# Gated cross-attention with a mixture of experts: ScalarE root, 64-row rope, halved first projection, ScalarE's queue for the first loads

### What is the reference?

```python
# x, ctx_1024: (4, 256, 128); 8 heads of 64; 8 experts with H = 512, top 2
def xattn(x, latents):                  # called with x = ctx_1024, latents = layernorm(x)
    xn = layer_norm(x) * gamma_x + beta_x
    ln = layer_norm(latents) * gamma_l + beta_l
    q  = (ln @ Wq) * scale
    k  = concat([rope_rotate(xn @ Wk), ln @ Wk])   # context keys carry rope, latent keys do not
    v  = concat([xn @ Wv, ln @ Wv])
    return softmax(q @ k.T) @ v @ Wo
# rope_rotate(k) = k * cos + concat([-k[32:], k[:32]]) * sin, over the 64 columns of a head
x = x + tanh(g_xattn) * xattn(ctx_1024, layernorm(x))
x = x + tanh(g_ffn) * top2_moe(layernorm(x))       # softmax router, relu experts, biases b1, b2
```

### Which lines change?

The eight or so small VectorE steps of the reciprocal root go; ScalarE takes a square root with a scale and a bias, and VectorE its reciprocal. The rope table is loaded as 64 rows (32 cosines, 32 sines); GpSimd makes a selection matrix from the identity, two products of TensorE spread the rows over 128 partitions, and ScalarE copies them out. The first key projection runs in two halves of 128 columns. The small tensors and the first pair's weights are issued by ScalarE's queue; the weights of each pair are loaded by themselves. The warm-up is 17 products, with 3 more behind the context transposes. Both context tiles are evacuated by ScalarE, tanh of the gates moves behind the first latent keys, and the turning back of the keys moves ahead of the third query projection.

```diff
-WARM_LOADS, WARM_NORM, WARM_TURNED = 29, 3, 3
+WARM_LOADS, WARM_KEYS, WARM_NORM, WARM_TURNED = 17, 3, 3, 3
+        rope_rows = sb("rope_rows", [2 * FREQS, S])
+        spread = sb("spread", [2 * FREQS, P])
...
             sp.dma_start(tokens[:, QT:KT, :], tokens_in[:, QT:KT, :]).then_inc(ld_x, 16)
-            sp.dma_start(small[:], small_in).then_inc(ld_small, 16)
-            sp.dma_start(qk[:, 0, KEY:TURNED], qk_in[:, 0]).then_inc(ld_qk_first, 16)
-            sp.dma_start(rope[:], rope_in).then_inc(ld_rope, 16)
-            sp.dma_start(qk[:, 1, KEY:TURNED], qk_in[:, 1]).then_inc(ld_qk_second, 16)
-            sp.dma_start(qk[:, 2:NP, KEY:TURNED], qk_in[:, 2:NP]).then_inc(ld_qk_rest, 16)
+            sp.dma_start(rope_rows[:], rope_in).then_inc(ld_rope, 16)
+            for p in range(1, NP):
+                sp.dma_start(qk[p][:, KEY:TURNED], qk_in[:, p]).then_inc(ld_qk[p], 16)
...
+                pe.wait_ge(ld_qk[p], 16)
...
+                for t in range(QT):
+                    pe.wait_ge(ctx_t_ok, t + 1)
+                    last = T.matmul(key_banks[p][0][:, tile(t)], qk[p][:, KEY, :], keys_t[:, tile(t)], start=True, stop=True)
+                last.then_inc(kc_ok, 1)
...
             pe.wait_ge(warm_ok, 1)
-            keep_warm(WARM_LOADS)
+            keep_warm(WARM_LOADS, u_bank)
             pe.wait_ge(ident_ok, 1)
+            pe.wait_ge(spread_ok, 3)
+            pe.wait_ge(ld_rope, 16)
+            for v in range(2):
+                fs = slice(v * FREQS, (v + 1) * FREQS)
+                last = T.matmul(sim[v][:, 0:S], spread[fs, :], rope_rows[fs, :], start=True, stop=True)
+            last.then_inc(rope_mm, 1)
             for t in range(QT):
                 pe.wait_ge(norm_ok[0], t + 1)
                 T.transpose(trp[t][:, 0:P], normed[:, t, :], ident).then_inc(ctx_tr, 1)
-            pe.wait_ge(norm_ok[1], 1)
-            T.transpose(l_bank[:, 0:P], normed[:, OWN, :], ident).then_inc(lat_tr, 1)
-            pe.wait_ge(ld_qk_first, 16)
-            pe.wait_ge(ctx_t_ok, QT)
+            keep_warm(WARM_KEYS, u_bank)
+            for t, turned in enumerate((l_bank, y_bank)):
+                pe.wait_ge(norm_ok[1], t + 1)
+                T.transpose(turned[:, 0:P], normed[:, OWN + t, :], ident).then_inc(lat_tr, 1)
             project_context(0)
-            pe.wait_ge(norm_ok[1], QT)
-            T.transpose(y_bank[:, 0:P], normed[:, OWN + 1, :], ident).then_inc(lat_tr, 1)
...
+            act.dma_start(small[:], small_in).then_inc(ld_small, 16)
+            act.dma_start(qk[0][:, KEY:TURNED], qk_in[:, 0]).then_inc(ld_qk[0], 16)
+            act.wait_ge(eps_ok, 2)
+            A.activation(eps_std[:], eps[:], ACT.Sqrt)
+            for part, scale in enumerate((1.0, 1.0 + EPS)):
+                ts = slice(part * QT, (part + 1) * QT)
+                act.wait_ge(moments_ok[part], QT)
+                A.activation(std[:, ts], mv[:, ts, 1], ACT.Sqrt, scale=scale, bias=eps[:, part:part + 1]).then_inc(std_ok[part], 1)
             act.wait_ge(ld_small, 16)
-            A.activation(tanh_gates[:], gates, ACT.Tanh).then_inc(gates_ok, 1)
-            act.wait_ge(ctx_tr, QT)
-            A.activation(keys_t[:, tile(1)], trp[1][:, 0:P], ACT.Identity, scale=affine_x[:, 0:1], bias=affine_x[:, 1:2]).then_inc(ctx_t_ok, 1)
+            for t in range(QT):
+                act.wait_ge(ctx_tr, t + 1)
+                A.activation(keys_t[:, tile(t)], trp[t][:, 0:P], ACT.Identity, scale=affine_x[:, 0:1], bias=affine_x[:, 1:2]).then_inc(ctx_t_ok, 1)
+            act.wait_ge(rope_mm, 1)
+            for v in range(2):
+                A.activation(rope[:, v], sim[v][:, 0:S], ACT.Copy).then_inc(rope_ok, 1)
             act.wait_ge(kl_ok, 1)
             A.activation(k_latents[:, 0], key_banks[0][1][:, 0:S], ACT.Copy).then_inc(lat_ok[0], 1)
+            A.activation(tanh_gates[:], gates, ACT.Tanh).then_inc(gates_ok, 1)
             softmax_exp(0)
...
+            for t in range(QT, KT):
+                token_stats(t)
+            token_rstd(0)
+            token_moments(1)
+            norm(0)
+            token_rstd(1)
+            norm(1)
...
-            dve.wait_ge(ctx_tr, 1)
-            V.tensor_scalar(keys_t[:, tile(0)], trp[0][:, 0:P], affine_x[:, 0:1], affine_x[:, 1:2], ALU.mult, ALU.add).then_inc(ctx_t_ok, 1)
-            for t in range(QT, KT):
-                norm(t, lat)
...
+            pool.wait_ge(ident_ok, 1)
+            rows_of = [slice(v * FREQS, (v + 1) * FREQS) for v in range(2)]
+            at = [spread[fs, :].rearrange("p (h t f) -> p h t f", h=2, t=2) for fs in rows_of]
+            unit = [ident[fs, fs].rearrange("p (h t f) -> p h t f", h=1, t=1) for fs in rows_of]
+            G.tensor_scalar(at[0], unit[0].broadcast_to([FREQS, 2, 2, FREQS]), 1.0, None, ALU.mult).then_inc(spread_ok, 1)
+            for t, sign in enumerate((-1.0, 1.0)):
+                G.tensor_scalar(at[1][:, :, t:t + 1, :], unit[1].broadcast_to([FREQS, 2, 1, FREQS]), sign, None, ALU.mult).then_inc(spread_ok, 1)
```

More of the change, by code:

```diff
@@ L82, in flamingo_kernel @@
         ident = ident_tile[:]
+        FREQS = HEAD_DIM // 2
+        rope_rows = sb("rope_rows", [2 * FREQS, S])
+        spread = sb("spread", [2 * FREQS, P])
         rope = sb("rope", [P, 2, S])
-        qk = sb("qk", [P, NP, 3, P])
+        qk_tile = sb("qk", [P, NP, 3, P])
+        qk = [qk_tile[:, p] for p in range(NP)]
         wvo_raw = sb("wvo_raw", [P, NP, 2, D])
@@ L91, in flamingo_kernel @@
         mv = sb("mv", [P, KT, 2])
-        var = sb("var", [P, KT])
-        root_t = sb("root_t", [P, KT])
-        root_q = sb("root_q", [P, 2, KT])
+        eps = sb("eps", [P, 2])
+        eps_std = sb("eps_std", [P, 2])
+        std = sb("std", [P, KT])
         rstd = sb("rstd", [P, KT])
@@ L162, in flamingo_kernel @@
         ld_ctx, ld_x, ld_small, ld_rope, ld_wvo, ld_b2 = (sem(f"ld_{n}") for n in ("ctx", "x", "small", "rope", "wvo", "b2"))
-        ld_qk_first, ld_qk_second, ld_qk_rest = sem("ld_qk_first"), sem("ld_qk_second"), sem("ld_qk_rest")
+        ld_qk = [sem(f"ld_qk{p}") for p in range(NP)]
+        spread_ok = sem("spread_ok")
+        rope_mm = sem("rope_mm")
+        rope_ok = sem("rope_ok")
         ones_ok = sem("ones_ok")
@@ L167, in flamingo_kernel @@
         ld_w12 = [sem(f"ld_w12_{e}") for e in range(E)]
-        ctx_step = sem("ctx_step")
-        lat_step = sem("lat_step")
+        eps_ok = sem("eps_ok")
+        stats_ok = [sem("ctx_stats_ok"), sem("lat_stats_ok")]
+        moments_ok = [sem("ctx_moments_ok"), sem("lat_moments_ok")]
+        std_ok = [sem("ctx_std_ok"), sem("lat_std_ok")]
+        rstd_ok = [sem("ctx_rstd_ok"), sem("lat_rstd_ok")]
         norm_ok = [sem("norm_ctx_ok"), sem("norm_lat_ok")]
@@ L262, in project_context @@
             def project_context(p):
-                if p == 1:
-                    pe.wait_ge(ld_qk_second, 16)
-                elif p:
+                pe.wait_ge(ld_qk[p], 16)
+                if p > 1:
                     pe.wait_ge(rope_mul, 1 if p == 2 else p)
-                T.matmul(key_banks[p][0][:, 0:S], qk[:, p, KEY, :], keys_t[:, CONTEXT], start=True, stop=True).then_inc(kc_ok, 1)
+                if p:
+                    T.matmul(key_banks[p][0][:, 0:S], qk[p][:, KEY, :], keys_t[:, CONTEXT], start=True, stop=True).then_inc(kc_ok, 1)
+                    return
+                for t in range(QT):
+                    pe.wait_ge(ctx_t_ok, t + 1)
+                    last = T.matmul(key_banks[p][0][:, tile(t)], qk[p][:, KEY, :], keys_t[:, tile(t)], start=True, stop=True)
+                last.then_inc(kc_ok, 1)
             def project_latents(p):
@@ L276, in project_latents @@
                     pe.wait_ge(lat_ok[p - 1], 1)
-                T.matmul(key_banks[p][1][:, 0:S], qk[:, p, KEY, :], keys_t[:, LATENTS], start=True, stop=True).then_inc(kl_ok, 1)
+                T.matmul(key_banks[p][1][:, 0:S], qk[p][:, KEY, :], keys_t[:, LATENTS], start=True, stop=True).then_inc(kl_ok, 1)
             def project_queries(p):
@@ L281, in project_queries @@
                 for v, w in enumerate((QUERY, TURNED)):
-                    last = T.matmul(query_banks[p][:, tile(v)], qk[:, p, w, :], keys_t[:, tile(OWN)], start=True, stop=True)
+                    last = T.matmul(query_banks[p][:, tile(v)], qk[p][:, w, :], keys_t[:, tile(OWN)], start=True, stop=True)
                 last.then_inc(q_mm, 1)
@@ L288, in scores @@
                 pe.wait_ge(rope_mul, p + 1)
+                if p == 0:
+                    pe.wait_ge(rope_ok, 2)
                 if 0 < p < NP - 1:
@@ L340, in project_out, with keep_warm @@
                 T.matmul(y_banks[p][h % 2][:, tile(h % 2)], u_t[:, p, h % 2, :], w_vo[:, h, :], start=True, stop=True).then_inc(y_mm, 1)
-            def keep_warm(n):
+            def keep_warm(n, idle):
                 for _ in range(n):
-                    T.matmul(sim[0][:, tile(0, 2)].rearrange("p (t q) -> p t q", q=P), warm[:],
```

(48 more changed lines are left out.)

### Where does the old version spend its time?

The page is one execution under the profiler, slowest core; times in us unless marked ns, Lnnn a source line. Parts: engine busy times, 40 slices in busy tenths (PEclk is TensorE's granted clock), DMA queues, the critical chain, the costliest instruction groups (busy, mean ns, idle before and its releaser), DMA issues.

```text
span 52.4 us, 1064 instructions; the slowest of 8 cores (51.6 to 52.4 us)
## 1 busy us (share of the span) xinstructions
PE 48.0 (92%) x373; PEld 42.5 (81%) x373; DVE 33.5 (64%) x114; ACT 25.8 (49%) x75; POOL 7.3 (14%) x15
## 2 busy tenths in 40 slices
PE   1999958999999999999899999999999999999910
PEld 1777636886989888879799998879999999999900
DVE  0079947854989877499595761985799875104530
ACT  3501030200894298799895633020089999577000
POOL 4100440700000000000000000000000039981000
PEclk9999999999999999999999999999999999999999
DMA  0495999989999899993000000000000000000001
GB/s 0 139 162 77 295 235 272 241 266 354 344 363 347 254 347 310 394 316 135 0 0 0 0 0 19 0 0 0 0 0 0 0 0 0 0 0 0 13 0 50
DMA packets 2725, 6.46 MB, mean 123 GB/s; under 512 B 416, under 2 KB 1312, under 8 KB 2720
## 3 DMA queue, kind: packets, MB, share of 16 engines
q1 hardware_dynamic: 2720, 6.39, 41.0%
HBM read 6.32 MB, written 0.07 MB: 122 GB/s over the span
## 4 chain that ended last, share of the span: by engine, by line
PE 85%; DVE 9%; issue 1%; POOL 0%; POOLq 0%
PE sim L345 13%; PE sim L359 8%; PE trp L359 7%; PE trp L306 5%; PE l_bank L373 5%; PE k_bank L373 5%; DVE neg_max L555 5%; PE sim L294 4%; PE y_bank L373 3%; PE l_bank L277 3%; PE k_bank L269 3%; PE sim L298 3%; PE sim L296 2%; DVE pt_lo L565 2%; PE y_bank L340 2%; PE trp L282 2%
## 5 line engine op out<-in xcount | busy, mean ns | idle before, releaser
L345 PE MATMUL sim<-warm 128*128 128x256 bf16 x35 | 7.0, 383 | 1.0 <-POOL warm L788 1.0
L345 PEld LDWEIGHTS sim<-warm 128*128 128x128 bf16 x35 | 4.7, 138 | 2.7 <-POOL warm L788 1.0
L476 ACT ACTIVATE probs<-sim,neg_max 128x512 f32<-128x512 f32 x6 | 4.1, 684 | 4.8 <-DVE neg_max L555 4.8
L804 POOL TENSOR_TENSOR b_parts<-b,r_w 128x1024 f32<-128x1024 f32 x1 | 1.9, 1896 | 32.3 <-DVE r_w L768 32.3
L565 DVE TENSOR_TENSOR pt_lo<-trp,pt_hi 128x512 fp32r<-128x512 f32 x8 | 5.4, 686 | 1.1 <-ACT pt_hi L481 1.0
L555 DVE TENSOR_REDUCE neg_max<-sim 128x1 f32<-128x512 f32 x6 | 3.9, 684 | 2.3 <-PE sim L298 2.3
L495 ACT ACTIVATE hidden<-up_scaled,small 128x128 f32<-128x128 f32 x12 | 3.7, 388 | 3.2 <-DVE up_scaled L706 3.2
L481 ACT ACTIVATE pt_hi<-trp 128x512 fp32r<-128x512 f32 x8 | 4.7, 596 | 0.7 <-PE trp L306 0.6
L306 PE MATMUL trp<-ident,probs 128*128 128x128 f32 x32 | 4.7, 275 | 0.2 <-DVE pt_lo L565 0.2
L306 PEld LDWEIGHTS trp<-ident,probs 128*128 128x128 f32 x32 | 3.7, 141 | 0.9 <-issue 0.7
L495 ACT ACTIVATE hidden<-trp,small 128x128 f32<-128x128 f32 x12 | 3.4, 363 | 1.3 <-PE k_bank L373 0.6
(11 more groups left out here) (171 smaller groups left out, 111.3 us busy)
## 6 DMA issues: line engine op xcount, KB each, us to landing
w<-in_w SPq DMA_DIRECT2D x8, 512.0 KB, 11.9
wvo_raw<-in_wvo SPq DMA_DIRECT2D x1, 512.0 KB, 6.9
b<-in_b SPq DMA_DIRECT2D x1, 512.0 KB, 15.6
tokens<-in_tokens SPq DMA_DIRECT2D x2, 128.0 KB, 2.2
qk<-in_qk SPq DMA_DIRECT2D x2, 128.0 KB, 3.7
rope<-in_rope SPq DMA_DIRECT2D x1, 256.0 KB, 4.3
qk<-in_qk SPq DMA_DIRECT2D x1, 256.0 KB, 5.8
out_x<-y_acc SPq DMA_DIRECT2D x1, 64.0 KB, 1.6
```

The source lines that it names most:

```text
L345: T.matmul(sim[0][:, tile(0, 2)].rearrange("p (t q) -> p t q", q=P), warm[:], warm[:].rearrange("p (t q) -> p t q", t=1).broadcast_to([P, ...
L476: A.activation(probs[:, h % 4, :], score_banks[h][:], ACT.Exp, bias=neg_max[:, h:h + 1], accum_out=sums[:, h:h + 1]).then_inc(exp_ok, 1)
```

### How fast was the old version?

| | before |
|---|---|
| time, median of 3 runs | 54.17 us (54.11 to 54.23) |
| profiled execution, its own time | 54.08 us |
| its span, slowest core | 52.4 us (cores 51.6 to 52.4) |
| TensorE busy | 48.0 us, 92% |
| VectorE busy | 33.5 us, 64% |
| ScalarE busy | 25.8 us, 49% |
| GpSimd busy | 7.3 us, 14% |
| share of the chain that ended last | TensorE 85%, VectorE 9% |
| granted TensorE clock | 1.000 (core 5: 0.998) |

### Faster or slower?

Slower: a run takes 5.4% more time than it did.

| | before | after |
|---|---|---|
| time | 54.23 us (median of 5: 54.11 to 54.40 and one of 59.80) | 57.29 and 57.31 us (median of all 5: 59.01) |
| ratio after / before | | 1.0535, 95% interval 1.0476 to 1.0595 |
| slowest core of those executions | 52.4 us (profiled) | 55.3 and 54.9 us |

The change made the kernel slower by 5.3%; the quotient of the times in the table, 1.057, lies inside the interval.

What follows compares the result with a forecast made beforehand. The prediction took TensorE's in-order stream, 85% of the chain of waits, as the bound. Its terms, 0.5 + 0.8 - 0.1 = 1.2 us, took 54.17 to 52.97, put at 53.0 us, range 52.3 to 53.7.

Steps and rivals of the forecast that it cites:

- the block then ends near 4.6 us: Start of TensorE's stream: taking off 12 of 29 warm-ups at 0.208 us each moves the block's end from 7.09 us.
- whatever this start gains should arrive at the end: Whole kernel after the start: nothing later hangs on an absolute time such as a landing, so the 1.2 us carries through.
- the sum: Start of the kernel: 0.5 + 0.8 - 0.1 = 1.2 us gained, taking 54.17 to 52.97 us.
- the two paces: Warm-up products on TensorE: 0.208 us each at the start, 0.11 us each late in the kernel.
- the strongest way to slower: TensorE, 7 to 11 us: gaps after the short warm-up keep the slow pace, about 3 us more, 56.0 us; slower 0.10.
- 0.88 us each: Two 256-column fp32 rope products on TensorE behind the warm-up: price counted for each, ending near 6.55 us.
- 0.8 less 0.1: Latent norms no longer behind the context keys' evacuation save about 0.8 us; serial evacuation of those keys on ScalarE returns 0.1.
- 0.5 was forecast: Context norms: one ScalarE root replaces seven VectorE steps, so transposes start 0.5 us earlier.
- second table load: ScalarE ahead of the first exponential: the 1.28 us load falls where ScalarE idled 2.71 us and costs nothing.

### Why was the prediction wrong?

**The main cause.** The change cut the bf16 warm-up products ahead of TensorE's real work from 29 to 17 without having work ready behind them. TensorE then idles, 0.2 to 1.8 us by core. In the trace the core that idled 1.8 us ran its first projections at half pace, 0.85 instead of 0.44 us each, and one that idled 1.5 us ran at half pace from the rope products on, 1.22 instead of 0.70 us for the two; that cost them 1.7 and 1.5 us on top of the late landing. One core of eight is enough. With the 29 products put back alone, and all else of the change kept, the kernel took 54.23 to 54.46 us, ratio to before 0.9987 (0.9959 to 1.0014), against 1.0535 (57.3 us) with the change. With the 17 products alone in the kernel before, it took 56.24 us, ratio 1.0321 (1.0253 to 1.0389).

**The step that failed.** The prediction said that 12 warm-ups could be taken off, that the block then ends near 4.6 us, and that "whatever this start gains should arrive at the end". The end of the block was right (4.5 to 4.9 us). That its products were a mere delay was wrong: they bridge the wait for the first data, and the sum put the cost of a gap behind them at nothing. The prediction knew the two paces, 0.208 and 0.11 us for a warm-up, and used the ratio to price the rope products, but not to ask what a gap does. It did name this as the strongest way to slower, with 56.0 us and a chance of 0.10; 57.3 us came. The chance was far too low: its own sum had the rope rows land 0.2 us after the block ended, on one core, and it did not ask how the landing varies over the eight.

**The landing.** The rope products were put at 4.8 us, by another transfer's arrival on one core. The rows landed between 4.9 and 6.5 us, different on each core. The price of the products was wrong the other way: 0.88 us each was counted, and the two took 0.70 us together (1.22 us on the core that was at half pace), so on the core with a landing at 5.24 us they ended at 6.08 us, not at 6.55. With 29 products and a landing at 6.89 us a core kept its pace and ended at 52.5 us; with 17 and one at 6.54 us a core ended at 53.8 us.

**The sum.** It took the first query projection of the slowest core of before, at 8.92 us; the median core had it at 8.3. The warm-up block that the change was to shorten lay on the chain of waits of three of those eight cores only; the chains of the other five ran from the landing of the token tiles over VectorE's norms. On a core of the changed kernel that kept its pace it starts at 7.8 us, so the gain at that point is 0.5 us, and 0.9 us at the end (50.9 against a median of 51.8 us), not 1.2. From the first transpose to the first query projection 0.7 us was to be saved (0.8 less 0.1), and 0.1 was: it took 1.83 us on that slowest core and takes 1.71 us here. Two costs were left out: the first key projection in halves takes 0.74 instead of 0.44 us on the chain, and three warm-up products of 0.33 us together stand in between. That this core starts the projection 1.1 us before the slowest core of before, close to the 1.2 of the sum, is luck: the transposes came 1.0 us earlier where 0.5 was forecast.

**What held.** The second table load was hidden: on a core with the change the first exponential still waited 1.2 us for VectorE. The gain on a core with an early landing and no loss of pace is real (50.9 us), but the kernel is timed by its slowest core: with 29 products and all else of the change its gain is nothing (ratio 0.9959 to 1.0014), and in the trace the slowest core, at 52.5 us, waited for the rope rows until 6.89 us.

The Trainium skill, page "TensorE: Matmul & The Clock Gate", section "HAM oscillation — how this bites in real kernels", says that TensorE's clock goes back to half rate when waits for DMA leave it idle. The traces agree in kind: 0.50 after the gap, then 1.00 again. They show it after gaps of 1.3 to 2.7 us.

**What stays open.** Which core loses its pace after a given gap is settled only in the main. In the four traces of kernels with 17 products (the change, the change without its rope part, the change without its queue part, the kernel before with the short warm-up) the gap was 1.2 us or more on 17 cores, and 16 of them took over 1 us longer from the end of the gap to their first scores than the quickest core of that kernel (for the kernel before, than its cores with 29 products); it was shorter on 15, and 4 of those did. With landings within 0.03 us of each other one core kept the pace and another did not. No run filled the gap in another way with the block kept at 17, so that the gap costs the time, and not the shorter block as such, rests on this count.

In the two executions that carry the ratio the slowest cores took 54.9 and 55.3 us. Their spans are known, their traces are not, so that they lost time in the same way is inferred; their mean clocks are 1.000, so it was not the recorded fall to 0.50, and they lie 1.1 and 1.5 us above the traced core that fell to 0.50 (53.8 us). The full change loses 3.1 us and the 17 products alone 1.8 us in the kernel before; what makes the difference was not found.

### What carries over to other kernels?

In this kernel the warm-up products at the head of TensorE's stream were worth what they bridged, and the rule to try elsewhere is to keep them running until the latest core's first data have landed, not until the usual core's. Before cutting them, read the landings on all cores, and see which wait comes behind the last one; a gap there can cost more than the products did. Where the slowest of eight cores sets the time, a change that makes the median core faster and the spread wider is a loss, so compare the spans of all cores first.

### What did the runs show of the hardware?

- TensorE's fall came late. On core 7 of the change it was idle until 6.67 us, at full pace from there to about 8.6, and only then at 0.50, until 12 us. All 12 falls to 0.50 at the start that these traces record came behind a gap of 1.3 to 2.7 us (11 with 17 products, one in the kernel before with 24); gaps of 1.5 us after the change, and of 0.9 to 1.0 us in four other places, left a core at full pace.
- A slow pace need not show in the granted clock. Core 3 ran at half pace to about 10.5 us under a recorded 1.00; the durations of like products showed it. The Trainium skill, page "TensorE: Matmul & The Clock Gate", section "Seeing it yourself", warns that the clock events of a trace can be unreliable, and this case agrees.
- A core that falls once has a mean clock of 0.966 to 0.969 in the list of cores. The kernel before had no core there in 20 executions beside these runs; its version with 17 warm-up products had at least one in each of four.
- One 64 KB load, third in SyncE's queue, took 3.2 to 5.2 us from issue to landing with two loads on ScalarE's queue beside it, and 2.7 to 3.2 us as the fifth with none there.
